# Where DVE's reciprocals of the softmax sums stand in its instruction order

**Profile.** How to read it: one execution, slowest core, us unless ns; L and a number is a source line. 1 busy time by engine, 2 the same in 40 slices (tenths; PEclk the granted TensorE clock), 3 DMA queues, 4 the chain that set the end, 5 groups by cost and what they waited for, 6 DMA issues and landing times.

```text
span 128.4 us, 2459 instructions; the slowest of 8 cores (126.2 to 128.4 us)
## 1 busy us (share of the span) xinstructions
PE 106.9 (83%) x885; PEld 89.3 (70%) x885; DVE 85.9 (67%) x213; ACT 78.3 (61%) x202; POOL 63.3 (49%) x89
## 2 busy tenths in 40 slices
PE   0126999987787969698996899999989999897992
PEld 0116999866565846376994899889868767485991
DVE  5769874899684774487999384899685674458002
ACT  3789497959796676446970296889495471003810
POOL 8301729919738365137954079923383665006000
PEclk9999999999999999999999999999999999999999
DMA  4899999996000000000000000000000000000001
GB/s 104 189 337 287 348 232 179 294 354 231 17 3 5 0 0 0 5 0 0 0 0 0 5 0 3 0 5 0 0 3 0 5 0 0 0 0 0 5 0 61
DMA packets 2732, 8.57 MB, mean 67 GB/s; under 512 B 288, under 2 KB 1184, under 8 KB 2720
## 3 DMA queue, kind: packets, MB, share of 16 engines
q1 hardware_dynamic: 2720, 8.42, 22.8%
HBM read 8.22 MB, written 0.20 MB: 66 GB/s over the span
## 4 chain that ended last, share of the span: by engine, by line
PE 49%; DVE 19%; POOL 11%; ACT 7%; issue 6%; DMA 6%; SPq 1%; DVEq 0%; ACTq 0%
PE bank L364 17%; POOL probs L508 9%; DMA wqkv<-in_wqkv 6%; PE bank L616 5%; ACT rel_part L641 4%; PE bank L938 4%; PE bank L520 4%; PE bank L913 4%; DVE wk_low L1201 3%; PE bank L396 3%; PE bank L750 3%; PE bank L927 2%; PE bank L920 2%; DVE xhat L253 2%; DVE nmax L454 2%
## 5 line engine op out<-in xcount | busy, mean ns | idle before, releaser
L508 POOL TENSOR_TENSOR probs<-probs,rsum 112x448 f32<-112x448 f32 (+2 forms) x30 | 24.9, 846 | 19.7 <-DVE rsum L944 11.2
L467 ACT ACTIVATE probs<-bank,nmax 112x224 f32<-112x224 f32 (+1 forms) x48 | 21.5, 468 | 4.2 <-DVE nmax L454 4.1
L454 DVE TENSOR_REDUCE nmax<-bank 112x2 f32<-112x448 f32 (+2 forms) x30 | 16.9, 601 | 4.1 <-PE bank L920 2.9
L234 POOL TENSOR_TENSOR lnrs<-lnve,mhalf 128x1 f32<-128x1 f32 x8 | 4.7, 594 | 16.3 <-DVE lnve L229 16.3
L488 DVE COPY PT<-bank 128x512 f32<-128x512 f32 (+1 forms) x14 | 9.0, 653 | 4.9 <-PE bank L750 4.8
L648 DVE TENSOR_TENSOR rel<-bank,rel_part 64x384 fp32r<-64x384 f32 x16 | 8.9, 555 | 4.9 <-ACT rel_part L641 4.6
L295 ACT CAST xnH<-bank 128x256 fp32r<-128x256 f32 x6 | 1.9, 376 | 16.1 <-PE bank L288 16.1
L488 ACT COPY PT<-bank 112x448 f32<-112x448 f32 (+1 forms) x10 | 5.5, 554 | 9.8 <-PE bank L927 5.0
L641 ACT ACTIVATE rel_part<-bank,pack 64x384 fp32r<-64x384 f32 x16 | 10.0, 622 | 2.5 <-PE bank L616 1.8
L288 PE MATMUL bank<-pack,xhat 128*128 128x128 f32 x16 | 3.9, 344 | 7.9 <-DVE xhat L318 6.1
L467 ACT ACTIVATION_READ_ACCUMULATOR probs<-bank,nmax 112x1 f32 (+1 forms) x48 | 10.2, 213 | 0.0
(11 more groups left out here) (170 smaller groups left out, 329.9 us busy)
## 6 DMA issues: line engine op xcount, KB each, us to landing
fc<-in_fc SPq DMA_DIRECT2D x2, 768.0 KB, 16.1
fc<-in_fc SPq DMA_DIRECT2D x2, 576.0 KB, 20.1
wk<-in_wk SPq DMA_DIRECT2D x1, 768.0 KB, 14.0
wq<-in_wq SPq DMA_DIRECT2D x1, 768.0 KB, 14.1
hot_whole<-in_hot SPq DMA_DIRECT2D x1, 672.0 KB, 9.2
wqkv<-in_wqkv SPq DMA_DIRECT2D x1, 576.0 KB, 7.2
wv<-in_wv SPq DMA_DIRECT2D x1, 576.0 KB, 14.8
wo<-in_wo SPq DMA_DIRECT2D x1, 576.0 KB, 21.0
```

Of the source, the lines that this page charges most:

```text
L454: nc.vector.tensor_reduce(nmax[0:view.shape[0], u % RING, 0:view.shape[1]], view, AX.X, ALU.max, negate=True)\
L467: nc.scalar.activation(probs[u % PROBS][0:rows, t, 0:cols], view[:, t, :], ACT.Exp, bias=nmax[0:rows, u % RING, t:t + 1], accum_out=esum[0 ...
L508: nc.gpsimd.tensor_tensor(view, view, scale.broadcast_to(list(view.shape)), ALU.mult).then_inc(self.scaled, 1)
```

**Starting point.**

| | us |
|---|---|
| time, median of 3 (129.32 to 129.46) | 129.44 |
| profiled execution: time | 130.16 |
| profiled execution: span of the slowest core (core 3) | 128.4 |
| spans of the eight cores | 126.2 to 128.4 |
| TensorE busy | 106.9 (83%) |
| DVE busy | 85.9 (67%) |
| ScalarE busy | 78.3 (61%) |
| GpSimd busy | 63.3 (49%) |

**Computes.**

```python
attn = attn.reshape(-1, N, N)            # scores with the relative positions added
attn = jax.nn.softmax(attn, axis=-1)
out = jnp.einsum('bqk,bkc->bqc', attn, v)
```

**Patch.** All reciprocals stay, one instruction for each unit. The reciprocal of unit 2 now stands ahead of round 0, and that of unit 1 ahead of the copies of the values. In round p the reciprocal of unit 2p+3 stands between the two maxima, and that of unit 2p+4 after the place of the copy of unit 2p and before that of unit 2p+1, whether or not these copies are DVE's. The function serves both attention stages.

```diff
                 self.dve_max(dve, 2)
                 self.dve_reciprocals(dve, 0)
                 self.dve_max(dve, 3)
+                self.dve_reciprocals(dve, 1)
                 self.dve_late_v(dve)
-                self.dve_reciprocals(dve, 1)
+                self.dve_reciprocals(dve, 2)
                 for p in range(n):
-                    if p + RING // 2 < n:
+                    more = p + RING // 2 < n
+                    if more:
                         self.dve_max(dve, 2 * p + RING)
+                    if p + 1 < n:
+                        self.dve_reciprocals(dve, 2 * p + 3)
+                    if more:
                         self.dve_max(dve, 2 * p + RING + 1)
-                    if p + 1 < n:
-                        self.dve_reciprocals(dve, 2 * p + 2)
                     for u in (2 * p, 2 * p + 1):
                         if self.pt_engine(u) == 1:
                             self.copy_probs(dve, u, nc.vector.tensor_copy)
-                    if p + 1 < n:
-                        self.dve_reciprocals(dve, 2 * p + 3)
+                        if more and u % 2 == 0:
+                            self.dve_reciprocals(dve, 2 * p + RING)
                     for g in self.ended(p - 1):
                         self.dve_values(dve, g)
```

**Forecast.** No engine was taken as always full; a loop through the engines bounds the attention stages, with 3.4 us of TensorE waits as the most gainable. 129.44 - 2.0 + 0.3 = 127.7 us, range 126.3 to 129.4.

**Effect.** The kernel now needs 2.8% less time.

The kernel takes 125.73 us (median; 125.45 to 126.14) against 129.38 us for the kernel before beside it: a ratio of 0.9722, with a 95% interval of 0.9693 to 0.9750. It is 3.65 us faster. The spans of the eight cores are 122.5 to 124.0 us (126.2 to 128.4 before); the clock stayed at 1.000.

What follows compares the result with a forecast made beforehand.

Steps and rivals of the forecast that it cites:

- These 3.4 us are the most that this mechanism can give directly: Both attention stages: TensorE waited 2.9 and 0.5 us for GpSimd's products before transposes; claimed as the most directly gainable.
- A little over half of the bound, 2.0 us: Both attention stages: earlier reciprocals let GpSimd's products begin sooner, taking 2.0 us of the 3.4 us off.
- At most 0.5 us in the second attention stage: At its start two products fill 2.05 us of chain; TensorE has other work for most of that wait.
- 0.3 us for the hold on DVE: DVE's reciprocal waits for exponentials just begun: copy 1.0 us later, next maxima 0.4 us; 0.3 us charged for all rounds.
- The way to the other side: DVE's hold before the second copy delays maxima, then exponentials, in eight rounds: 130.6 us; chance of slower 0.15.
- GpSimd's 11.2 us behind reciprocals: Attention stages: GpSimd's products stood idle for 11.2 us behind a reciprocal.

**Why the prediction was right or wrong.**

The direction was right and the size too small: 127.7 us was forecast, with 126.3 to 129.4 as the range, and 125.73 us was measured, 3.65 us faster in place of 1.7. The main cause of the gain is that GpSimd's products no longer start late behind reciprocals that stood in DVE's queue behind maxima and copies. It is shown by a kernel with DVE's old order in which the products wait for the exponentials alone: it took 124.76 us against 129.72, 4.96 us less (its output is not normalised, but the work is the same). The mechanism was the one forecast; what was wrong is the size of its main term, 2.0 us where the moved reciprocals gave 4.6 without the hold on DVE, and the smaller term against it, 0.3 us where that hold took 0.9.

- **"These 3.4 us are the most that this mechanism can give directly."** This is the step that failed. The bound was summed from idle time in the rows of the matmuls (2.9 and 0.5 us). The weight loads of the same transposes waited 7.4 us for products (4.6, 1.0 and 1.8), and a weight load comes ahead of its matmul, so the row of the matmul shows only the part of the stall that is left when the matmuls before it have ended (1.01 us on the load and 0.80 on the matmul at one place). The 7.4 us in turn are more than came: the kernel whose products wait for the exponentials alone gained 4.96. In the kernel after, 0.5 of the 7.4 us is left, but 3.8 us of other waits stand ahead of the same transposes. The sum of all the listed waits of weight loads in the first stage fell from 8.9 to 6.4 us, 2.5 less, and the stage by 2.56 us. The Trainium skill says in "Perfetto Trace Analysis", section "Tensor Engine Instruction (MATMUL, LD_WEIGHTS)", that the profiler estimates a matmul's end and that TensorE can pull weight loads ahead of matmuls in flight; this case's trace agrees with the second: before the change, a weight load began at 45.41 us while a matmul ran from 45.30 to 45.69. That the ends are estimates, no run here shows.
- **A little over half of the bound, 2.0 us.** Mis-sized both in the bound and in the fraction. With the reciprocal that the change put ahead of DVE's second copy moved behind it, so that no copy waits for exponentials, the kernel took 125.15 us against 129.72, 4.6 us less. The waits for products came off almost whole, and the second product of a pair was hardly late: in one pair of the kernel after the even product ran from 43.72 to 44.66 us and the odd one began at 44.84. Moving the odd reciprocal alone gave 1.69 us, moving the even one alone 1.88 us, and the sum, 3.57, falls about 1.0 us short of the 4.6. Part of that may need both, part may come from the odd reciprocal's place between the maxima, which it has in the kernel with 4.6 us and not in the one where it moved alone; no run separates the two. That the sum is nearly the change's 3.65 is luck, since neither half has the hold on DVE that the change has. A round that starts sooner may also let the next one's maxima and exponentials start sooner; this is not shown.
- **At most 0.5 us in the second attention stage.** It gave 0.88 us (46.75 to 45.87 us on one core), again a wait read from the matmuls' rows (0.5 us) where the weight loads had 1.8.
- **0.3 us for the hold on DVE.** The hold was seen rightly and in about its size: DVE stood idle 0.81 us for exponentials ahead of a copy, where 1.0 us was forecast. That "most of that falls where the copy isn't needed at once" held for two of the four long holds on one core (0.81 to 0.87 us each): behind those of the second stage no matmul waited. In the first stage the copy empties one of only two banks for transposes, and TensorE waited 0.80 us for it at one hold and 0.16 at the other, and at each a further 0.29 us for the next copy in DVE's order. With this reciprocal behind both copies the ratio to the kernel before was 0.9650 in place of 0.9722, so the hold costs about 0.9 us, three times the forecast. It hid in the result because the gain was mis-sized the other way by more.
- **The way to the other side, maxima that come later by 0.4 us in eight rounds.** It came small and in two rounds, not eight. Behind the first hold the next maxima began 5.88 us after the first products, where it was 5.65 before the change and 5.37 with the reciprocal behind both copies. Exponentials waited 0.42 and 0.43 us for maxima in two rounds, 0.20 and 0.23 before. The larger cost of the hold came through a transpose bank.

The hold is plain in the trace: DVE stood idle 0.81 us before the reciprocal until ScalarE's exponentials were done, and the copy behind it, which began without a wait when it stood ahead of the reciprocal, started only then. By the Trainium skill, "TensorE: Matmul & The Clock Gate", section "Architectural detail: the array is 16× 32×32, not 1× 128×128", ScalarE and DVE take their queues strictly in order; the trace agrees at this place.

The prediction also took GpSimd's 11.2 us behind reciprocals for all of its products' idle time. They are the second stage's alone, of 19.7 us in both; the sum did not use them.

Between the kernel with the reciprocals behind both copies (125.15 us) and the one whose products wait for no reciprocal (124.76 us) lie 0.4 us, and their intervals meet. The traces put 0.2 us of it into the first stage (20.69 and 20.47 us); why the first stage is that much shorter stays open.

**What to carry to other kernels.**

A tiny instruction that gates another engine belongs where its input becomes ready in the queue, not where the loop's text puts it; but what stands behind it in that queue inherits its wait, so look at what each of those instructions frees (here one of two banks) before putting it ahead of them. To bound what a stall of TensorE is worth, sum the idle time of the weight loads, not of the matmuls alone: here that gave 7.4 us where at most 5.0 came, and the matmuls gave 3.4, which was exceeded. When two events of a pair are late, test each alone and both together, without any new wait: here each alone gave 1.7 to 1.9 us, and the best kernel with both 4.6.

**What the runs showed that was not expected.**

The profiled execution of the kernel before was 4.4 us longer in span than that after (128.4 and 124.0 us), more than the 3.65 us of the times. The rest of the difference, 0.75 us, is an accident of one core, outside the attention; that execution also took 130.16 us where the others took 129.23 to 129.46. Before, on core 3, the low part of the key weights on DVE and of the value weights on GpSimd overlapped like this (the first row is GpSimd's instruction ahead of that, on the query weights):

```profile
59.66 3.59 POOL L1088 TENSOR_TENSOR wq_low<-wq,wq_high 128x1536 fp32r<-128x1536 f32 x1
62.05 5.39 DVE L1201 SCALAR_TENSOR_TENSOR wk_low<-wk,wk_high 128x1536 fp32r<-128x1536 f32 x1
63.15 2.68 POOL L1090 TENSOR_TENSOR wv_low<-wv,wv_high 128x1152 fp32r<-128x1152 f32 x1
```

After, on core 6:

```profile
56.98 3.54 POOL L1091 TENSOR_TENSOR wq_low<-wq,wq_high 128x1536 fp32r<-128x1536 f32 x1
59.38 2.76 DVE L1204 SCALAR_TENSOR_TENSOR wk_low<-wk,wk_high 128x1536 fp32r<-128x1536 f32 x1
60.46 4.16 POOL L1093 TENSOR_TENSOR wv_low<-wv,wv_high 128x1152 fp32r<-128x1152 f32 x1
```

One of the two is long on each of the 16 cores: DVE 5.39 us where GpSimd took 2.68, or GpSimd 4.16 us where DVE took 2.76. On the other seven cores before and all eight after, DVE's took 2.73 to 2.78 us. Only DVE's is ahead of the residual add: from the first stage's first add to the first MLP's the core with the long one took 12.21 us (55.16 to 67.37), core 6 after 11.28 (52.48 to 63.76), 0.93 us less; every other core of both profiles took 11.27 to 11.30. By the Trainium skill, "SBUF — State Buffer", section "Who interferes with whom", a DVE instruction with two inputs in SBUF contends with a GpSimd instruction that reads SBUF; the trace agrees with these four durations. DVE's ended 1.6 us after the end of a GpSimd instruction in both: on core 6 after that on the query weights (60.52 and 62.14 us), on core 3 only after the next one too (65.83 and 67.44 us), though DVE's had started 1.10 us ahead of that one. So 5.39 is not DVE's own work grown longer; DVE seems to have stood behind one GpSimd instruction on the one core and behind two on the other. What decides between the two, no run here shows.
